# A vision tower: the second batch pair's patches by halves of the variables, and batch norm from one product of sums and squares

### What does this kernel compute?

```python
# x: (4 batch, 64 channels, 128 time, 64 variables)
def tok(x, W):                                   # 16 patches of 16 steps, stride 8
    patches = transpose(edge_pad(x, 8)[:, :, idx, :], (0, 4, 2, 3, 1))
    xf = rfft(patches, axis=-2, norm='ortho')    # folded into W: the kernel's spec
    x_emb = concatenate([real(xf), imag(xf)], -1) @ W.T
    return x_emb.reshape(B, V * N, -1)           # token = variable * 16 + patch

def mixer(x, ...):                               # x = layernorm(h)
    xp, res = split(x @ in_w.T + in_b, 2, -1)
    xconv = causal_conv4(xp) + conv_b            # along the tokens
    dA, dB = exp(xconv @ dt), xconv @ B_w.T
    yc = cumsum(cumprod(dA, 1) * dB, axis=1)
    y = concatenate([dB[:, :1], yc[:, 1:] - yc[:, :-1] * dA[:, 1:]], 1) @ C_w.T
    out = y * silu(res) @ out_w.T + out_b + xconv
    mean = out.mean(axis=(0, 1))
    var = mean_of((out - mean) ** 2, axis=(0, 1))
    return (out - mean) * rsqrt(var + 1e-05) * gamma + beta

h = tok(x, W)
h = h + mixer(layernorm(h), ...)
h = h + attention_and_experts(layernorm(h), ...)
```

### What does the change do?

For pair 1, `patches(2)` and `patches(3)` now each take half of the variables over the whole time axis, so that each one makes a whole 512-token half; `patches(2)` therefore waits for both of pair 1's input transfers. The mixer's functions take a pair and a half (`mixer_scale(p, c)` and the like, where they looped over the halves before; their instructions are the same), the second element-wise part of `mixer_scan` is a function of its own, `mixer_states`, and the order of the calls on PE, ACT and DVE is new. Pair 1's first half is begun inside pair 0's chain. Products for B of both pairs go to banks 6 and 7, so pair 1's wait for pair 0's sums.

Batch norm takes the mean of pair 0 times -2 as a shift (`bn_mean` divides by all tokens, so the product gives half of pair 0's mean), squares around it as the sums become available, and makes mean and shifted mean square with one product of two columns; the variance is the second less the squared distance of mean and shift.

PE also gets products of zeros with zeros (128x128 by 128x128, results not used): 12 ahead of the weights' products, 8 behind them, and 3, 6, 8, 10 and 0 at five places of pair 1's chain. The second half of the token weights goes by ACT's queue, and the parameters' transfer is issued after the first input has landed.

```diff
+HOLD = 8
+HOLD_FOR = (3, 6, 8, 10, 0)
+WARM = 12
...
         def tokens(n, half, q):
 
-            p, hf = divmod(n, 2)
-            src = ps[CHAN * q:CHAN * (q + 1), 2 * hf + half, 0:256].rearrange("c (m v) -> c m v", v=VARS)
-            dst = H[CHAN * half:CHAN * (half + 1), p, :].rearrange("c (v f q m) -> c f q m v", f=2, q=2, m=4)[:, hf, q]
-            return dst, src
+            p, g = divmod(n, 2)
+            src = ps[CHAN * q:CHAN * (q + 1), 2 * g + half, 0:256]
+            rows = slice(CHAN * half, CHAN * (half + 1))
+            if p == 0:
+                dst = H[rows, p, :].rearrange("c (v f q m) -> c f q m v", f=2, q=2, m=4)[:, g, q]
+                return dst, src.rearrange("c (m v) -> c m v", v=VARS)
+            dst = cut(H[rows, p, :], g).rearrange("c (v f m) -> c f m v", f=2, m=8)[:, q]
+            return dst, src.rearrange("c (m v) -> c m v", v=VARS // 2)
+
+        def bank_of(p, c, late):
+
+            return 4 + c + 2 * late if p == 0 else 2 * c + late
...
             sp.dma_start(dft, dft_d).then_inc(tokw_in, 16)
-            for i in range(2):
-                sp.dma_start(tokW[i].rearrange("k i m -> k (i m)"), tok_W[:, TOK * i:TOK * (i + 1)]).then_inc(tokw_in, 16)
+            sp.dma_start(tokW[0].rearrange("k i m -> k (i m)"), tok_W[:, 0:TOK]).then_inc(tokw_in, 16)
...
-            act.dma_start(params[:], params_d).then_inc(params_in, 16)
+            act.dma_start(tokW[1].rearrange("k i m -> k (i m)"), tok_W[:, TOK:2 * TOK]).then_inc(tokw_in, 16)
...
+            act.wait_ge(x_in[0], 16)
+            act.dma_start(params[:], params_d).then_inc(params_in, 16)
...
-            patches_out(0, (0,))
-            patches_out(1, (0,))
+            patches_out(0)
+            patches_out(1)
             act.wait_ge(params_in, 16)
-            mixer_norm(0)
-            mixer_inner(0)
-            patches_out(2, (0, 1))
-            mixer_decay(0)
-            patches_out(3, (0,))
-            mixer_norm(1)
-            mixer_inner(1)
-            mixer_decay(1)
-
-
-            act.wait_ge(negmean_ready, 1)
-            for p in range(PAIRS):
-                act.activation(tile(1 + p), mix[:, p, :], ACT.Square, bias=negmean,
-                               accum_out=sqs[:, p:p + 1]).then_inc(sqs_ready, 1)
+            mixer_square(0, 0)
+            mixer_square(0, 1)
+            mixer_norm(0, 0)
+            mixer_norm(0, 1)
+            mixer_inner(0, 0)
+            mixer_inner(0, 1)
+            mixer_silu(0)
+            patches_out(2)
+            mixer_decay(0, 0)
+            mixer_decay(0, 1)
+            mixer_square(1, 0)
+            mixer_norm(1, 0)
+            mixer_inner(1, 0)
+            patches_out(3)
+            mixer_square(1, 1)
+            mixer_decay(1, 0)
+            mixer_norm(1, 1)
+            mixer_inner(1, 1)
+            act.wait_ge(shift_ready, 1)
+            act.activation(tile(0), mix[:, 0, :], ACT.Square, bias=shift, accum_out=sqs[:, 0:1]).then_inc(sqs_ready, 1)
+            mixer_decay(1, 1)
+            mixer_silu(1)
+
+
+            for c in range(2):
+                act.wait_ge(o_ready, 3 + c)
+                act.activation(cut(tile(2), c), cut(mix[:, 1, :], c), ACT.Square, bias=shift,
+                               accum_out=sqs[:, 1 + c:2 + c]).then_inc(sqs_ready, 1)
             act.wait_ge(bnvar_ready, 1)
-            settle(act.activation(bnscale, ps[:, 5, 0:1], ACT.Ln, bias=par("eps5")))
+            settle(act.activation(bnscale, var, ACT.Ln, bias=par("eps5")))
             act.activation(bnscale, bnscale, ACT.Exp, scale=-0.5).then_inc(bnrstd_ready, 1)
...
+            def mixer_states(p, c):
+                rows, bank = slice(32 * p, 32 * p + 32), 6
+                h, first = HALF * c, 1 if c == 0 else 0
                 dve.wait_ge(csum_ready, 2 * p + c + 1)
...
             patches_out(0)
             patches_out(1)
-            mixer_scale(0)
-            mixer_conv(0)
+            mixer_scale(0, 0)
+            mixer_scale(0, 1)
+            mixer_conv(0, 0)
+            mixer_conv(0, 1)
+            patches_out(2)
             mixer_scan(0, 0)
+            mixer_states(0, 0)
+            mixer_scan(0, 1)
+            mixer_states(0, 1)
+            mixer_scale(1, 0)
+            mixer_gate(0, 0)
+            mixer_gate(0, 1)
+            mixer_conv(1, 0)
+            mixer_sum(0, 0)
+            mixer_sum(0, 1)
             patches_out(3)
-            mixer_scan(0, 1)
-            mixer_scale(1)
-            mixer_gate(0)
-            mixer_sum(0)
-            mixer_conv(1)
+            dve.wait_ge(o_ready, 2)
+            dve.tensor_tensor(tot0, sums[:, 0:1], sums[:, 1:2], ALU.add).then_inc(tot_ready, 1)
             mixer_scan(1, 0)
+            dve.wait_ge(bnmean_ready, 1)
+            dve.tensor_scalar(shift, ps[:, 5, 0:1], -2.0, None, ALU.mult).then_inc(shift_ready, 1)
+            mixer_scale(1, 1)
+            mixer_states(1, 0)
+            mixer_conv(1, 1)
             mixer_scan(1, 1)
-            mixer_gate(1)
-            mixer_sum(1)
+            mixer_states(1, 1)
+            mixer_gate(1, 0)
+            mixer_gate(1, 1)
+            mixer_sum(1, 0)
+            mixer_sum(1, 1)
 
 
             dve.wait_ge(o_ready, UNITS)
             dve.tensor_reduce(tot, sums, AX.X, ALU.add).then_inc(tot_ready, 1)
-            dve.wait_ge(bnmean_ready, 1)
-            dve.tensor_scalar(negmean, ps[:, 4, 0:1], -1.0, None, ALU.mult).then_inc(negmean_ready, 1)
-            dve.wait_ge(sqs_ready, 2)
-            dve.tensor_tensor(vtot, sqs[:, 0:1], sqs[:, 1:2], ALU.add).then_inc(vtot_ready, 1)
+            dve.wait_ge(sqs_ready, 3)
+            dve.tensor_reduce(qtot, sqs, AX.X, ALU.add).then_inc(vtot_ready, 1)
+            dve.wait_ge(bnmean_ready, 2)
+            dve.wait_ge(shift_ready, 1)
+            dve.tensor_scalar(negmean, ps[:, 5, 0:1], -1.0, None, ALU.mult).then_inc(negmean_ready, 1)
+            settle(dve.tensor_tensor(dist, ps[:, 5, 0:1], shift, ALU.add))
+            settle(dve.tensor_tensor(dist, dist, dist, ALU.mult))
+            dve.tensor_tensor(var, ps[:, 5, 1:2], dist, ALU.subtract).then_inc(bnvar_ready, 1)
             dve.wait_ge(bnrstd_ready, 1)
...
+            pe.wait_ge(pads_blank, 3)
+
+            def idle_products(count):
+
+                for _ in range(count):
+                    pe.matmul(ps[:, 4, 0:P], zeros[:, 0:P], zeros[:, 0:P], start=True, stop=True)
+
+            idle_products(WARM)
             pe.wait_ge(tokw_in, 48)
...
-                p, hf = divmod(n, 2)
-                xb = xs[n % 3]
+                p, g = divmod(n, 2)
                 if steps[0] == 0:
                     pe.wait_ge(x_in[n], 16)
+                    if n == 2:
+                        pe.wait_ge(x_in[3], 16)
                     if p:
-                        pe.wait_ge(h_ready, 2 * hf + 2)
-                        pe.wait_ge(h_moved, 2 * hf + 2)
+                        pe.wait_ge(h_ready, 2 * g + 2)
+                        pe.wait_ge(h_moved, 2 * g + 2)
                 for r in steps:
-                    if hf and r == STRIDE:
-                        pe.wait_ge(pad_ready, p + 1)
+                    if r == STRIDE and n in (1, 2):
+                        pe.wait_ge(pad_ready, n)
                     for half in range(2):
                         rows = slice(CHAN * half, CHAN * (half + 1))
                         for q in range(2):
-                            t = 4 * STRIDE * q + r
-                            mm = pe.matmul(ps[CHAN * q:CHAN * (q + 1), 2 * hf + half, 0:256], spec[rows, r, :],
-                                           xb[rows, t:t + 3 * STRIDE + 1:STRIDE, :], start=r == 0, stop=r == PATCH - 1)
+                            if p == 0:
+                                t = 4 * STRIDE * q + r
+                                moving = xs[n][rows, t:t + 3 * STRIDE + 1:STRIDE, :]
+                            else:
+                                moving = xs[(2 + q) % 3][rows, r:r + 7 * STRIDE + 1:STRIDE, VARS // 2 * g:VARS // 2 * (g + 1)]
+                            mm = pe.matmul(ps[CHAN * q:CHAN * (q + 1), 2 * g + half, 0:256], spec[rows, r, :], moving,
+                                           start=r == 0, stop=r == PATCH - 1)
                 if steps[-1] == PATCH - 1:
                     mm.then_inc(patches_ready, 1)
...
+            def mixer_ssm(p, c):
                 rows = slice(32 * p, 32 * p + 32)
-                for c in range(2):
-                    pe.wait_ge(xconv_ready, 2 * p + c + 1)
-                    one(4 - 4 * p + c, par("ssm_dt"), cut(xconv[p], c), rows)
-                    pe.wait_ge(sres_ready, 2 * p + c + 1)
-                    one(6 - 4 * p + c, par("ssm_B"), cut(xconv[p], c), rows).then_inc(ssm_ready, 1)
+                pe.wait_ge(xconv_ready, 2 * p + c + 1)
+                one(bank_of(p, c, 0), par("ssm_dt"), cut(xconv[p], c), rows)
+                if p == 0:
+                    pe.wait_ge(sres_ready, c + 1)
+                else:
```

(196 more changed lines are left out.)

### What does the profiler show before the change?

How to read it: one execution, slowest core, us unless ns; L and a number is a source line. 1 busy time by engine, 2 the same in 40 slices (tenths; PEclk the granted TensorE clock), 3 DMA queues, 4 the chain that set the end, 5 groups by cost and what they waited for, 6 DMA issues and landing times. The chain is left out here.

```text
span 426.6 us, 7074 instructions
## 1 busy us (share of the span) xinstructions
PE 374.5 (88%) x2686; PEld 199.0 (47%) x2686; DVE 268.0 (63%) x461; ACT 216.8 (51%) x331; POOL 123.0 (29%) x104
## 2 busy tenths in 40 slices
PE   1999986836768999999999998979989899999996
PEld 1765432202325774473543534344446455555554
DVE  0012484592388898889879866526868777477472
ACT  1014733612772153376687788777476345345350
POOL 1007970000025011113043335421409053063060
PEclk9999986865798558859999999899999999999999
DMA  7970000020005358000000000836405504610101
GB/s 271 432 286 11 2 0 0 5 95 1 1 0 131 92 134 207 22 14 2 14 4 15 2 14 15 183 90 204 150 2 106 117 6 157 215 51 2 26 0 25
DMA packets 15516, 33.07 MB, mean 78 GB/s; under 512 B 7084, under 2 KB 7340, under 8 KB 14972
## 3 DMA queue, kind: packets, MB, share of 16 engines
q1 hardware_dynamic: 11676, 30.76, 24.3%
q10 hardware_dynamic: 3808, 1.87, 1.6%
HBM read 21.35 MB, written 1.18 MB: 53 GB/s over the span
## 5 line engine op out<-in xcount | busy, mean ns | idle before, releaser
L1031 DVE TENSOR_REDUCE small<-ps 128x1 f32<-128x512 f32 (+3 forms) x160 | 92.2, 631 | 19.0 <-PE ps L1363 17.9
L811 ACT ACTIVATE early<-ps 128x1024 f32<-128x1024 f32 (+3 forms) x96 | 74.6, 809 | 37.2 <-PE ps L1382 35.9
L845 ACT ACTIVATE early<-ps 128x512 f32<-128x512 f32 x96 | 56.5, 599 | 61.2 <-PE ps L1438 54.8
L1438 PE MATMUL ps<-QT,KT 64*128 64x512 f32 x384 | 69.9, 408 | 4.4 <-ACT early L845 4.4
L1363 PE MATMUL ps<-KT,QT 64*128 64x512 f32 (+3 forms) x192 | 66.0, 486 | 0.2
L1195 PE MATMUL ps<-work,params 128*128 128x512 f32 (+2 forms) x104 | 50.1, 687 | 16.3 <-DVE work L924 9.9
L1382 PE MATMUL ps<-QT,KT 64*128 64x512 f32 (+3 forms) x192 | 50.9, 425 | 1.9 <-ACT early L811 1.6
L1438 PEld LDWEIGHTS ps<-QT,KT 64*128 64x128 f32 x384 | 38.1, 184 | 28.6 <-issue 19.3
L545 POOL TENSOR_SCALAR_AFFINE_SELECT early<-early 128x512 f32<-128x512 f32 x32 | 20.4, 637 | 98.6 <-ACT early L811 98.6
L1398 PE MATMUL ps<-early 128*32 128x512 f32 (+3 forms) x384 | 44.0, 539 | 0.3 <-ACT work L782 0.3
L1363 PEld LDWEIGHTS ps<-KT,QT 64*128 64x128 f32 x192 | 35.8, 232 | 13.9 <-DVE small L1031 11.7
(11 more groups left out here) (170 smaller groups left out, 554.4 us busy)
## 6 DMA issues: line engine op xcount, KB each, us to landing
early<-routing_weights SPq DMA_DIRECT2D x64, 128.0 KB, 3.1
early<-in_x SPq DMA_DIRECT2D x2, 2304.0 KB, 17.1
early<-in_x SPq DMA_DIRECT2D x2, 2048.0 KB, 12.6
QT<-high SPq DMA_DIRECT2D x16, 128.0 KB, 2.6
QT<-high SPq DMA_DIRECT2D x8, 256.0 KB, 4.7
QT<-low SPq DMA_DIRECT2D x8, 256.0 KB, 5.0
KT<-kparts SPq DMA_DIRECT2D x12, 128.0 KB, 2.7
work<-in_rope SPq DMA_DIRECT2D x2, 512.0 KB, 5.4
```

Of the source, the lines that this page charges most:

```text
L811: act.activation(PT[:, G % 4, 2 * a:2 * a + 2, 0:w], ps[:, bank:bank + 2, 0:w], ACT.Exp, scale=float(HD) ** -0.5).then_inc(probs_ready, 1)
L845: act.activation(silu1[:, n % 4, :], ps[:, n % 3, :], ACT.Silu).then_inc(silu_ready, 1)
L1031: dve.tensor_reduce(dst, src, AX.X, ALU.max).then_inc(maxed, 1)
L1438: return pe.matmul(ps[:, bank, :], w[rows, q, i, :], cut(t[b], c)[rows], start=term == 0, stop=term == 2)
```

### How fast was the old version?

| what | us |
|---|---|
| median of 3 runs | 429.92 |
| lowest, highest | 426.68, 431.17 |
| the profiled execution's own time | 428.3 |
| its span | 426.6 |
| PE busy | 374.5 (88%) |
| DVE busy | 268.0 (63%) |
| ACT busy | 216.8 (51%) |
| mean granted TensorE clock | 0.904 |

### What happened to the run time?

Faster: a run takes 3.4% less time than it did.

| what | before | after |
|---|---|---|
| median, us | 428.71 (4 runs) | 415.72 (4 runs) |
| lowest, highest | 426.68, 431.17 | 411.31, 418.74 |
| profiled execution, its span | 428.3, 426.6 | 415.93, 414.2 |
| PE busy, DVE busy, ACT busy | 374.5, 268.0, 216.8 | 378.4, 270.2, 216.0 |

The ratio is 0.966, 95% interval 0.956 to 0.976: 3.4% faster, inside the predicted range (419.5, 413 to 426). It is the ratio of fast runs: the slowest of the four after (418.74) was in the slower state and counts in the median only. PE's busy time rises by 3.9 us, but 15.7 us of it are the idle products, as this row shows, so the kernel's own products took 10 to 12 us less. The time came out of waits and out of products that ran at the higher clock.

What follows compares the result with a forecast made beforehand. No engine was the bound: a chain of PE, DVE and ACT links led to batch norm's affine step. Chain 9, batch norm 2, later idle products 0.5, less 1 at the start, gave 10.5 us: 419.5 us expected, range 413 to 426.

Steps and rivals of the forecast that it cites:

- Affine step as the gate: Batch norm's affine step, starting at 107.32 us: everything later waits for it, so bringing it forward shortens the kernel by as much.
- The start: Weights' products before the patches: 8 idle products lose 2.7 us, token weights may land 1.5 us earlier; about 1 us lost.
- The chain: Links of both pairs up to the last sum: new order and halves end it near 93 instead of 102.06 us, 9 us.
- its last states: End of pair 0's chain: at 65.83 us before, near 60.5 with the same durations in the new order.
- the last sum near 93 us: End of pair 1's links: its scans run while the second half goes through its links; 93 instead of 102.06 us.
- What the idle products inside the chain do: Later idle products: mostly fill waits and may hold the clock, which fell to 0.50 around batch norm; about 0.5 us gained.
- Batch norm: From last sum to affine step: one short square, one product, four small DVE steps; about 3.3 instead of 5.26 us, 2 us.

### Why was the prediction right, and where its terms were not?

**The outcome.** The kernel got 13 us faster (428.71 to 415.72 us) because the affine step of batch norm, for which everything later waits, starts 12.2 us earlier, at 95.13 instead of 107.32 us. Three gains make that up: 4.5 us until pair 0's second patches are copied out (28.25 instead of 32.74), 5.8 us in the chain of links from there to the reduction of the sums (63.5 instead of 69.3), and 1.9 us in batch norm (3.4 instead of 5.3). The span followed the affine step, 12.4 us shorter. Behind the first two stand the idle products, which had TensorE at the full clock for more of its real work, and the new order with pair 1's patches by halves; behind the third stands the new form of batch norm. PE was busy for 3.9 us more, but with 15.7 us of idle products in it. One at a time, the affine step came 4.3 us earlier by the new start, 3.3 by the new order, 1.9 by the new batch norm and, in the chain, 2.7 by the 27 idle products inside it. That these add up to 12.2 is partly chance, as the same start scatters by 2 us between executions.

**Affine step as the gate: right.** The prediction said that no engine bounds this part and that the affine step's start carries over to the end. In all eight kernels measured, 318.5 to 321.7 us lie between that start and the end of the span. A kernel with the new start alone moved that step by 4.3 us and took 424.97 against 430.33 us; one with the new order alone moved it by 3.3 us and took 426.42 against 430.33.

**The start: wrong sign.** It was forecast to lose about 1 us: 2.7 us for 8 idle products at 7.09/16 = 0.44 us each in place of a wait of 0.78 us, less 1.5 us for earlier token weights. It gained 4.5. The trace has the parts: the products of the token weights start 2.2 us earlier (7.06 instead of 9.27) and take 3.93 us instead of 7.09; from their end to the patches it takes 3.15 us instead of 0.78; from the patches' start to the copy it takes 14.1 instead of 15.6.

The 8 products were priced well for this trace: they took 3.43 us, where 3.5 was forecast. The failed step is what was put at nothing. The prediction kept the pace of the weights' products and of the patches, and together these took 4.7 us less (3.2 and 1.5), since in the kernel before both had begun at half pace. A smaller part is that the weights came 2.2 and not 1.5 us earlier. The price was met partly by luck: 0.44 us is the price at half pace, and in this execution the granted clock had fallen to 0.56 under the 8. Where it had not, they took 2.00 us, 0.25 each. With the start put alone into the kernel before, the weights' products took 3.79 us and the copy came 6.1 us earlier. No run has the 12 products in front without the moved transfers. That the pace goes by what PE did before, and not by the transfers, is read from the idle products themselves, which have one shape and wait for no transfer: 4.77 us for the first 24 records in that kernel, 0.20 each, and 0.125 each for the 16 behind the weights' products.

The granted clock reads 1.00 for the first products of the kernel before, so that column alone does not show it; their mean of 0.22 us per record against 0.12 after the idle products does. The patches of the kernel before show it too: as many records per us at their start as half of those later, under the same 1.00 (window, us, PE busy, records, PEclk, DMA share, GB/s). The Trainium skill, "TensorE: Matmul & The Clock Gate", section "What's actually happening", says that "the default state is throttled, and activity releases the throttle"; the two durations agree with it. The same page, under "Seeing it yourself", warns that clock events in the trace can be unreliable, and this 1.00 beside half-pace products agrees with that.

```profile
17.00:18.90 1.90, 1.76 (x17) 1.00 1.03 439
21.00:26.00 5.00, 5.00 (x99) 1.00 0.62 236
```

**The chain: right mechanism, 9 us forecast, 5.8 measured.** The prediction laid pair 0's links out in the new order with the durations of the kernel before. That was good: its last states end at 56.54 us, 28.3 behind the copy, and were forecast near 60.5, 27.8 behind it. What is missing was lost behind that, in pair 1's links, for which the prediction gives a result (the last sum near 93 us) and no durations. The runs show one place: PE stood idle for 3.0 us and then ran six records in 5.64 us that take 3.0 at the full clock. In the kernel before the same six had taken 5.78 us, so here the change won next to nothing. With 12 more idle products in that gap they took 3.04 us and the chain 60.9 us, near the 60 or so that the forecast of 93 us stands for. So the term that was too large is the chain's 9 us, by 3.2, and 2.6 of that is the low clock in the last links. Whether the prediction had reckoned these links at the full clock, or something else too short, it doesn't say.

**What the idle products inside the chain do: undersized.** They were credited with about 0.5 us for filling waits and perhaps holding the clock. Without those 27 the chain takes 66.2 us instead of 63.5, so they are worth 2.7 (1.5 against the slowest of the three traces that have them unchanged); the new order with none at all takes 65.8. Against the 69.3 us before, the order and the halves thus make 3.1 to 3.5 of the chain's 5.8, and the held clock 2.3 to 2.7. The parts do not simply add: the old order took 71.4 us behind the new start, so there the new order and the new batch norm without the 27 are worth 5.2.

**Batch norm: right, 2 us forecast, 1.9 measured.** The forecast was one short square and one product in place of two long squares and two products. With the old form put back the stretch from reduction to affine step is 5.3 us again. Behind it nothing was gained from the clock: the first eight records of the next stage take 6.56 us after and 5.40 before.

**How the sum came out.** Forecast: 9 + 2 + 0.5 - 1 = 10.5. Measured: 4.5 + 5.8 + 1.9 = 12.2, the held clock being inside the 5.8. Two errors of opposite sign, 5.5 us too little for the start and 3.7 too much for the chain with its clock, left the total near; that they nearly cancelled is luck. In both, products ran at another pace than the sum had them.

### What carries over to other kernels?

A chain that hands small pieces from engine to engine has to be laid out with PE durations at the clock that the links will really get, and any PE gap of a few us in front of a link is a reason to reckon with the slow duration (here 0.94 us a record instead of 0.51, behind 3.0 us of idle). It is not certain: with the new start alone, two records behind 4.5 us of idle took 1.23 us, and in the kernel before two such records behind the same wait took 2.07. Idle products that end just when the operand is ready are worth more than they look: 12 more in one gap took 2.6 us out of the chain, 27 gave 2.7. Ask what idle products do to the work behind them, and not only what they cost: here 4.7 us came from the pace of two stages behind them. Price a short product from a stretch whose pace is known, not from the first products of a kernel, whatever the granted clock column says.

### What did the runs show of the hardware that was not expected?

The same first instructions ran in two ways. The 12 idle products, the token weights' products and the 8 idle products took 4.77, 3.79 and 2.00 us in the kernel with the start alone, where the clock stayed full, and 5.34, 3.93 and 3.43 us in the kernel after, where the granted clock was 0.56 between 10.80 and 14.14 us although PE was busy throughout. The patches start at 12.51 in the one and 14.14 in the other. In the profiled executions of the kernels that have both groups of idle products, the third duration was 3.43 to 3.47 twice and 2.00 three times. The first two groups differ already. Counting the kernel that has only the 12 in front, the clock fell in three traces, and there the 12 took 5.25 to 5.38 us; in the three in which it stayed full they took 4.63 to 4.77. What decides between the two ways stays open; it moved the start of the patches by 1.6 us with the same instructions in front.

The stretch of the kernel after first (window, us, busy PE, PEld, DVE, ACT, POOL with instructions, PEclk, DMA share, GB/s):

```profile
10.80:14.14 3.34, 3.34 (x18) 3.22 (x17) 0.69 (x1) 0.60 (x1) 0.00 (x0) 0.56 0.97 412
```

and the same work in the kernel with the start alone:

```profile
10.57:12.50 1.93, 1.93 (x18) 1.81 (x17) 0.69 (x1) 0.60 (x1) 0.00 (x0) 1.00 0.98 415
```
